# Expert tiles of 256 rows, weights fetched per tile, attention weights in eight pieces, operands on 512 bytes

## The edit

Expert tiles have 256 rows (23 tiles). `W1` is no longer kept for all experts: each tile's own comes from HBM into one of two buffers, is split by ScalarE and VectorE into high and low parts, and so are the turned rows; the first product is five fp32r matmuls per 128 columns of F in place of two in float32. `b1` becomes the bias of Gelu. `wz` comes in eight pieces in steps 3 to 10, split by ScalarE and VectorE in steps 6 to 13; GpSimd has no part in it. The zero fill of the tail of `sorted_x` is 256 rows in place of 39 x 128. Tensors and parts of regions start at multiples of 128 bytes within regions and of 1,024 bytes for the large ones, by padding.

```diff
-TILES = TOK // P + EXPERTS - 1
-ROOM = TOK + P
-SLOTS = EXPERTS * ROOM + TILES * P
+TT = 2 * P
+TILES = TOK // TT + EXPERTS - 1
+ROOM = TOK + TT
+SLOTS = EXPERTS * ROOM + TT
...
+LINE = 32
+LEFT, RIGHT = 4128, 57336
+
+
+def up_to(words, multiple):
+
+    return -(-words // multiple) * multiple
...
     def take(self, *shape):
         n = int(np.prod(shape))
+        if n >= LINE:
+            self.at = up_to(self.at, LINE)
...
-        keep = region("keep", 10316 + TILES + EXPERTS - SEQS * RD + SEQS * EXPERTS)
+        KEEP = 10316 + 2 * LINE + TILES + EXPERTS - SEQS * RD + SEQS * EXPERTS
+        keep = region("keep", up_to(LEFT + KEEP, 256) - LEFT)
...
-        k.turned = region("turned", 2 * SEQS * (S + 1))
+        TURNED = up_to(2 * SEQS * (S + 1), 256)
+        k.turned = region("turned", TURNED)
...
+            both.enter_context(nc.sbuf_tensor("right_edge", [P, RIGHT % 256], F32, side="right"))
+            WZP = up_to(WZ, 256)
+            k.wz = both.enter_context(nc.sbuf_tensor("wz_high_and_b", [P, 2, WZP], F32R, side="right"))[:, :, 0:WZ]
...
-        k.rd = region("router_rows", SEQS * RD).take(SEQS, RD)
+        at = up_to(LEFT + keep.size, LINE // 4) + TURNED
+        k.rd = region("router_rows", up_to(at + SEQS * RD, 256) - at).take(SEQS, RD)
...
+    def load_rows(eng, row, r):
+
+        rows = k.sorted_x[bass.ds(row, TT), :].rearrange("(p a) d -> p a d", a=2)
+        eng.dma_start(k.xr[:, r, :, 0:D], rows).then_inc(k.x_dma[r], 16)
+        eng.dma_start(k.xr[:, r, :, D:2 * P], rows[:, :, DA:D]).then_inc(k.x_dma[r], 16)
+
+    def load_weights(eng, e, r):
+
+        eng.dma_start(k.raw[:, r, 0, :], A["w1a_e"][:, e, :]).then_inc(k.raw_dma[r], 16)
+        for half in range(2):
+            eng.dma_start(k.raw[DB * half:DB * (half + 1), r, 1, 0:F0], A["w1b_e"][:, e, :]).then_inc(k.raw_dma[r], 16)
...
+            for t, j, b in steps(sp, TILES, 1, 2, HEAD):
+                if live(t, 0, TILES, 2):
+                    e = expert(sp, t)
+                    wait(sp, w_low, 2 * t - 2)
+                    k.load_weights(sp, e, j)
+                    row = sp.value_load(k.tile_row[0:1, bass.ds(t, 1)], min_val=0, max_val=SLOTS - TT)
+                    wait(sp, t_in, t - 1)
+                    k.load_rows(sp, row, j)
+                i, cols = piece(t)
+                if i is not None:
+                    sp.dma_start(k.raw_a[:, cols], A["wz"][0:DA, cols]).then_inc(k.wz_in, 16)
+                    sp.dma_start(k.raw_b[0:DB, cols], A["wz"][DA:D, cols]).then_inc(k.wz_in, 16)
+                    sp.dma_start(k.raw_b[DB:P, cols], A["wz"][DA:D, cols]).then_inc(k.wz_in, 16)
...
-                        pe.matmul(o, w1a[:, m], xt[:, r, 0, :], start=True, stop=False)
-                        mm = pe.matmul(o, w1b[0:DB1, m], xt[0:DB1, r, 1, :], start=False, stop=True)
...
+                        pe.matmul(o, ws[:, r, 0, m], xt[:, r, AH, :], start=True, stop=False)
+                        pe.matmul(o, ws[:, r, 0, m], xt[:, r, AL, :], start=False, stop=False)
+                        pe.matmul(o, ws[:, r, 2, m], xt[:, r, AH, :], start=False, stop=False)
+                        pe.matmul(o, ws[:, r, 1, m], xt[:, r, BH, :], start=False, stop=False)
+                        mm = pe.matmul(o, ws[:, r, 1, m], xt[:, r, BL, :], start=False, stop=True)
...
+                    act.copy(ws[:, j, 0, :], raw[:, j, 0, 0:F0]).then_inc(w_high, 1)
+                    act.copy(ws[:, j, 1, :], raw[:, j, 1, 0:F0]).then_inc(w_high, 1)
...
+                i, cols = piece(t - 3) if isinstance(t, int) else (None, None)
+                if i is not None:
+                    act.wait_ge(k.wz_in, 48 * (i + 1))
+                    act.copy(k.wz[:, 0, cols], k.raw_a[:, cols]).then_inc(wz_high, 1)
+                    act.copy(k.wz[:, 1, cols], k.raw_b[:, cols]).then_inc(wz_high, 1)
...
+                    dve.wait_ge(w_high, 3 * t + 3)
+                    dve.tensor_tensor(ws[:, j, 2, :], raw[:, j, 0, 0:F0], ws[:, j, 0, :], ALU.subtract).then_inc(w_low, 1)
```

More of the change, by code:

```diff
@@ L71, in live, with steps @@
     return not isinstance(step, int) or first <= step - lag < n
-def steps(eng, n, depth, unroll):
-    head = -(-(depth + 3) // unroll)
+def steps(eng, n, depth, unroll, head=None):
+    head = head or -(-(depth + 3) // unroll)
     for t in range(head * unroll):
@@ L82, in steps @@
             yield b * unroll + j, j, b
-    for t in range(n, n + depth):
+    for t in range(n // unroll * unroll, n + depth):
         yield t, t % unroll, t // unroll
+LINE = 32
+LEFT, RIGHT = 4128, 57336
+def up_to(words, multiple):
+    return -(-words // multiple) * multiple
 class Region:
@@ L164, in tower @@
         with ExitStack() as left:
-            k.wide = Region(left.enter_context(nc.sbuf_tensor(
-                "wide", [P, 2 * EXPERTS * F0 + EXPERTS * FC * D], F32)), 2 * EXPERTS * F0 + EXPERTS * FC * D)
+            WIDE = EXPERTS * FC * D + 2 * 2 * (F0 + FC) + EXPERTS * D + 2 * FC
+            WIDE = up_to(WIDE, 256)
+            k.wide = Region(left.enter_context(nc.sbuf_tensor("wide", [P, WIDE], F32)), WIDE)
             with ExitStack() as right:
@@ L174, in tower @@
             both = ctx.enter_context(ExitStack())
[L175 to L179, removed]
+            both.enter_context(nc.sbuf_tensor("right_edge", [P, RIGHT % 256], F32, side="right"))
+            WZP = up_to(WZ, 256)
+            k.wz = both.enter_context(nc.sbuf_tensor("wz_high_and_b", [P, 2, WZP], F32R, side="right"))[:, :, 0:WZ]
+            k.raw_a = both.enter_context(nc.sbuf_tensor("wz_a", [P, WZP], F32, side="right"))
+            with nc.sbuf_tensor("wz_b", [P, WZP], F32, side="right") as raw_b:
+                k.raw_b = raw_b[:, 0:WZ]
+            k.wz_low = both.enter_context(nc.sbuf_tensor("wz_low", [P, WZP], F32R, side="right"))[:, 0:WZ]
+            k.we_split = left.enter_context(nc.sbuf_tensor("expert_w1_split", [P, 2, 3, F0], F32R))
+            k.x_split = left.enter_context(nc.sbuf_tensor("expert_rows_split", [P, 2, 4, TT], F32R))
             experts(nc, k, A)
-        k.rd = region("router_rows", SEQS * RD).take(SEQS, RD)
+        at = up_to(LEFT + keep.size, LINE // 4) + TURNED
+        k.rd = region("router_rows", up_to(at + SEQS * RD, 256) - at).take(SEQS, RD)
         attend(nc, k, A, both)
@@ L487, in _, with routing @@
             dve.tensor_copy(k.mix[0:DB1, 1, :], bank[1][0:DB1, 0:DL]).then_inc(mix_out, 1)
-def routing(k, b2_e):
+def routing(k, load_weights):
     lg = k.logits
     tile_no = k.consts[0:1, P + EXPERTS:P + EXPERTS + TILES]
-    w = k.turned.again(3 * D)
+    w = k.turned.again(2 * 2 * 2 * P)
     mx, total, low, ex = w.take(SEQS), w.take(SEQS), w.take(SEQS, EXPERTS), w.take(SEQS, EXPERTS)
@@ L499, in routing @@
     cmp, skips = w.take(TILES, EXPERTS)[0:1], w.take(TILES, EXPERTS)[0:1]
-    te, row = w.take(TILES)[0:1], w.take(TILES)[0:1]
-    zeros = w.take(D)
+    te, row, at = (w.take(TILES)[0:1] for _ in range(3))
+    zeros = w.take(2 * D)
     sem = k.sem
     did, exp_done, filled = sem("r_did"), sem("r_exp"), sem("r_filled")
-    FILLS, TILES_KNOWN, SHIFTED = 2, 15, 17
-    B2_AT = 5760
+    FILLS, TILES_KNOWN, SHIFTED = 2, 16, 18
     def fill(eng, experts_here):
@@ L510, in fill @@
             row = eng.value_load(k.fill_row[0:1, e:e + 1], min_val=e * ROOM, max_val=e * ROOM + TOK)
-            eng.dma_start(k.sorted_x[bass.ds(row, P), :], zeros).then_inc(filled, 16)
+            eng.dma_start(k.sorted_x[bass.ds(row, TT), :].rearrange("(p a) d -> p (a d)", a=2), zeros
+                          ).then_inc(filled, 16)
     def on_sync(sp):
-        sp.wait_ge(k.kept, SEQS)
-        k.b2 = k.turned.again(B2_AT).take(EXPERTS, D)
-        sp.dma_start(k.b2, b2_e.partition_broadcast(P)).then_inc(k.b2_in, 16)
         fill(sp, range(0, EXPERTS, 2))
@@ L519, in on_sync @@
         sp.wait_ge(did, TILES_KNOWN)
+        e = [sp.value_load(k.tile_expert[0:1, t:t + 1], min_val=0, max_val=EXPERTS - 1) for t in range(2)]
+        load_weights(sp, e[0], 0)
         sp.wait_ge(k.scattered, 16 * SEQS)
-        for t in range(3):
-            row = sp.value_load(k.tile_row[0:1, t:t + 1], min_val=0, max_val=SLOTS - P)
-            sp.dma_start(k.xr[:, t, :], k.sorted_x[bass.ds(row, P), :]).then_inc(k.x_dma[t], 16)
+        for t in range(2):
+            row = sp.value_load(k.tile_row[0:1, t:t + 1], min_val=0, max_val=SLOTS - TT)
+            k.load_rows(sp, row, t)
+        load_weights(sp, e[1], 1)
     def on_scalar(act):
@@ L558, in on_vector @@
         then(dve.tensor_reduce(row, skips, X, ALU.add))
-        then(dve.scalar_tensor_tensor(k.tile_row[0:1], tile_no, float(P), row, ALU.mult, ALU.add), False)
+        then(dve.scalar_tensor_tensor(at, tile_no, float(TT), row, ALU.mult, ALU.add))
+        then(dve.tensor_scalar(k.tile_row[0:1], at, float(EXPERTS * ROOM), None, ALU.min), False)
         assert count[0] == TILES_KNOWN
@@ L564, in on_vector @@
         then(dve.tensor_tensor(start, end_e, tiles_f, ALU.subtract))
```

(149 more changed lines are left out.)

42 lines of the change are left out of this document (10 added, 32 removed).

## The computation

```python
logits = xt @ Ws + bs
probs = softmax(logits)
routes, prob_max = argmax(probs), max(probs)
h = gelu(einsum('td,edf->etf', xt, W1) + b1[:, None, :])   # E=8, D=192, F=768
y = einsum('etf,efd->etd', h, W2) + b2[:, None, :]
out = take_along_axis(y, routes[None, :, None], axis=0)[0] * prob_max[:, None]
# then, on the layer-normed h, 16 heads of
qe = einsum('bsd,hed->bhse', e_s, Wqk); scores = einsum('bqd,bhkd->bhqk', e_s, qe)
# softmax over q, values by Wvk, and a last layer 192 -> 768 -> 192 with three low-rank experts
```

## The kernel as it stood

| what | us |
|---|---|
| runs | 1060.69, 1065.84, 1068.26 |
| profiled execution, own time | 1060.84 |
| span of its profile | 1059.0 |
| TensorE busy (share of span) | 976.4 (92%) |
| VectorE busy | 642.0 (61%) |
| ScalarE busy | 598.3 (56%) |
| GpSimd busy | 222.3 (21%) |
| expert stage, first transpose to last bias add | 210.28 to 415.29 |
| attention and last layer | 425.47 to the end |

### One profiled run, no edit

One profiled execution on the slowest core, in us unless ns is written; L12 is line 12 of the kernel. 1 busy time (PEld: TensorE's weight loads), 2 busy tenths in 40 slices (PEclk: granted clock), 3 DMA queues, 4 the chain that ended last, 5 costly groups with the idle time before them and its releaser, 6 DMA issues. The chain is left out here.

```text
span 1059.0 us, 24653 instructions
## 1 busy us (share of the span) xinstructions
PE 976.4 (92%) x7410; PEld 888.0 (84%) x7411; DVE 642.0 (61%) x1725; ACT 598.3 (56%) x2089; POOL 222.3 (21%) x407
## 2 busy tenths in 40 slices
PE   7989999179999996899999999999999999679998
PEld 6879888179999996788788888888989898469997
DVE  3835666532111111677878778778788776577765
ACT  2534444233434341576877777777777777575552
POOL 6513556542000001426111111111111110200000
PEclk9999999588999999899999999999999999879999
DMA  7778001351111110102000000000000000000001
GB/s 191 211 259 248 22 26 61 94 145 35 41 41 41 41 37 30 35 20 58 2 2 0 0 0 0 0 0 0 0 0 0 0 1 2 1 1 31 31 23 38
DMA packets 37373, 46.70 MB, mean 44 GB/s; under 512 B 5220, under 2 KB 33086, under 8 KB 36546
## 3 DMA queue, kind: packets, MB, share of 16 engines
q1 hardware_dynamic: 25362, 31.27, 9.7%
q0 software_dynamic: 4608, 9.44, 3.2%
q10 hardware_dynamic: 7344, 5.25, 1.6%
HBM read 28.11 MB, written 14.75 MB: 40 GB/s over the span
## 5 line engine op out<-in xcount | busy, mean ns | idle before, releaser
L1202 ACT ACTIVATE wz_a<-bank,attend_free 128x128 f32<-128x128 f32 x512 | 181.4, 367 | 112.2 <-DVE attend_free L1326 110.7
L1326 DVE TENSOR_REDUCE attend_free<-bank 128x4 f32<-128x512 f32 x128 | 88.0, 689 | 48.5 <-PE bank L1120 44.5
L1130 PE MATMUL bank<-tokens_turned,wz_high_and_b 128*128 128x256 f32 x384 | 108.3, 282 | 0.9 <-DVE tokens_turned L1365 0.9
L1132 PE MATMUL bank<-tokens_turned,wz_low 128*128 128x256 f32 x384 | 108.6, 283 | 0.0
L1131 PE MATMUL bank<-tokens_turned,wz_high_and_b 128*128 128x256 f32 x384 | 108.0, 281 | 0.0
L1133 PE MATMUL bank<-tokens_turned,wz_high_and_b 128*128 128x256 f32 x384 | 107.6, 280 | 0.0
L1134 PE MATMUL bank<-tokens_turned,wz_high_and_b 128*128 128x256 f32 x384 | 107.1, 279 | 0.0
L945 ACT ACTIVATE turned<-bank 128x384 f32<-128x384 f32 x78 | 37.4, 491 | 119.6 <-PE bank L916 119.6
L1202 ACT ACTIVATION_READ_ACCUMULATOR wz_a<-bank,attend_free 128x1 f32 x512 | 104.5, 204 | 0.0
L915 PE MATMUL bank<-turned 128*128 128x128 f32 x468 | 93.7, 282 | 8.2 <-issue 5.0
L916 PE MATMUL bank<-turned 65*128 65x128 f32 x468 | 93.1, 281 | 0.0
(11 more groups left out here) (313 smaller groups left out, 2689.1 us busy)
## 6 DMA issues: line engine op xcount, KB each, us to landing
wide<-in_w_e SPq DMA_DIRECT2D x4, 1152.0 KB
sorted_x<-wide SPq DMA_DIRECT2D x1, 3744.0 KB, 13.3
turned<-sorted_x SPq DMA_DIRECT2D x39, 96.0 KB, 1.9
sorted_y<-turned ACTq DMA_DIRECT2D x39, 96.0 KB, 1.6
wide<-in_w_e SPq DMA_DIRECT2D x4, 768.0 KB
out<-forward_free SPq DMA_DIRECT2D x32, 96.0 KB, 1.6
keep<-rows SPq DMA_DIRECT2D x16, 189.0 KB
wz_a<-in_wz SPq DMA_DIRECT2D x1, 1632.0 KB, 7.6
```

The costliest lines, as they stand in the source:

```text
L1130: pe.matmul(o, wz[:, 0, m], src[:, AH, :], start=True, stop=False)
L1132: pe.matmul(o, wz_low[:, m], src[:, AH, :], start=False, stop=False)
L1202: ins = act.activation(probs[:, par, a, :], bank[i][:, S * p:S * (p + 1)], ACT.Exp, bias=neg[:, par, a:a + 1], accum_out=sums[:, par, a:a ...
L1326: dve.tensor_reduce(neg[:, par, HP * odd:HP * (odd + 1)], bank[odd][:, :].rearrange("p (a b) -> p a b", a=HP), X, ALU.max, negate=True).th ...
```

## On the chip

About level: a run takes 0.39% less time than it did.

The changed kernel takes 1058.58 us (median of 20 runs, 1055.36 to 1062.5), the kernel before 1062.49 us beside it (median of 20, 1057.39 to 1068.26 but for one slow run of 1637.85, which the ratio leaves out); the ratio is 0.9961 with a 95% interval from 0.9947 to 0.9976. The forecast was 1044 us with a range from 1020 to 1066, so four fifths of the gain that it named did not come.

The account below looks back on a forecast made before the run. TensorE was taken to bound the expert stage, and the attention to run it without gaps. From 1065.8 us, 5 us for the expert stage and 17 us for aligned operand starts came off, giving 1044 us, range 1020 to 1066.

Parts of the forecast that it names:

- the step that credited the padding with 17 us: Attention and last stage: aligned operand starts give back up to 19 us plus a few; 17 us taken in all.
- the expert sum: Expert stage: 23 tiles of 256 rows at 7.87 us make 181 us against 189 us, 8 us less.
- the rival of 2 us lost in each of ten tiles: Expert stage: weight fetches and pieces delay TensorE, operand starts matter nothing; about 1081 us; slower by over 1% had 0.12.
- the 5 to 6 estimated: Expert stage: ScalarE busy 5 to 6 us of each 7.87 us tile, so it stays behind TensorE.
- the 2.0 MB a tile: Expert stage: DMA moves about 2.0 MB per tile while pieces come, near 263 GB/s, yet stays behind TensorE.
- The term of 5 us for the stage: Expert stage: net gain of 5 us, from 8 us less in tiles and about 3 us given back.
- the sum of 39 equal tiles: Expert stage of the kernel before: 39 tiles, one every 4.85 us, make 189 us.
- 3 us for filling and draining: Expert stage: filling and draining a pipeline of longer tiles gives about 3 us of the gain back.

## Review

### Why the prediction was wrong

The forecast was 1044 us, 21.8 below the 1065.8 it started from; the change moved 1062.49 to 1058.58 us, 3.9 us. The main cause of the miss is the step that credited the padding with 17 us. It had argued that the attention's single-pass matmuls of 256 columns, spaced 0.117 us, ran 5% behind the expert stage's 0.111 us per half because of where the operands start. The padding did the opposite: the spacing went from 0.1174 to 0.1197 us and the attention became 5.3 us longer. With all padding taken out of the changed kernel the spacing was 0.1174 us again, 64 steps of the attention took 4.4 us less, and the kernel took 1053.88 us, ratio to the kernel before 0.9907 [0.9883, 0.9930] against 0.9961 [0.9947, 0.9976] with it. So the padding gave back none of the 17 us and cost 4.4 us by the traces; the ratios, of two sessions, say 5.7. The 0.111 us was another kind of matmul (a half of a float32 product over 128 columns) and not a measure of what an aligned fp32r matmul would take.

The loss hangs on the place of the attention's weights: with only these unpadded the spacing was 0.1173 us and the ratio 0.9911 [0.9885, 0.9938]. Moving them 32 bytes off their place while leaving them padded gave 0.1184 us, about half-way, so both the starts and the wider pitch seem to count; how TensorE comes to lose 2.3 ns per matmul there stays open.

Tile by tile the expert sum was right in kind and near in size. It named 7.87 us for a tile of 256 rows and 8 us gained over the stage; the trace has 7.93 us, and 23 x 7.93 against 39 x 4.85 is 6.8 us. That it came so near is in part luck: the first product took 3.73 us and not 3.5, the second 3.77 and not 3.9. ScalarE and the transfers stayed behind TensorE as forecast: the period does not move while the attention's weights come in pieces, so the rival of 2 us lost in each of ten tiles did not happen. ScalarE was busy for 31.95 of 50 us there, 5.1 us per tile, within the 5 to 6 estimated. The transfers were less than the 2.0 MB a tile that were named, at 202 GB/s 1.6 MB, and the busiest of the 40 slices before reads 259 GB/s, not 263.

The term of 5 us for the stage missed two things of opposite sign. First, the kernel before had a stall that the sum of 39 equal tiles left out: GpSimd's subtraction of 7.07 us, a part of the weight splitting that the change takes off GpSimd, kept VectorE's copy of the tile's weights busy for 6.95 us in place of 0.56, TensorE stood still for 5.0 us, and its granted clock then read 0.76 over 10 us. One tile took 12.62 us where the others took 4.85. With the subtractions of the kernel before cut in eight pieces, that tile took 4.85 us and the one ahead of it, beside a cast on GpSimd, 5.63; the clock stayed full, and the kernel took 1055.95 us against 1063.54, ratio 0.9933 [0.9906, 0.9960]. The Trainium skill ("SBUF — State Buffer", section "SBUF: two separate sides") says that a VectorE instruction in a two-port mode and a GpSimd instruction share a port pair as an exclusive lock: whichever starts first holds it for its whole instruction while the other blocks. By that, the trace agrees in time: the copy ended 0.42 us after the subtraction that had started ahead of it (231.73 + 7.07 = 238.80, 232.27 + 6.95 = 239.22), the next copy 0.42 us after the second subtraction, and pieces let it through in 1.15 us. In which mode the copy ran no row shows.

Second, the start. The forecast had 3 us for filling and draining; the first transpose alone came 4.3 us later after the linear attention. At the end of routing SyncE issues rows and weights of two tiles; its last issue ended at 217.14 us, and ScalarE and TensorE, which had waited for the entry of the stage, began at 217.88 and 217.91. With the second tile's transfers moved into the expert stage, 10.44 us from the last row transfer to the first transpose became 7.13, and the ratio to the kernel before was 0.9909 [0.9882, 0.9937], of which the trace explains 3.3 us.

Put together from the traces: 6.8 us from the product and 7.8 from the stall that went, less 4.3 at the start, 1.4 in filling and draining, 5.3 in the attention and 1.1 in the passage to it and behind it, leaves 2.5 us. The medians show 3.9 (1062.49 - 1058.58); what the other 1.4 us are was not traced. The profiled execution shows no gain because 3.4 us more went before the end of the linear attention, where its granted clock read 0.58 from 70 to 80 us; two other executions with the same instructions there read 1.00.

### What to carry to other kernels

Before crediting an engine with a stage's period, look for the one step that breaks it: a sum of equal steps hides a single stall, and here taking that stall out of the kernel before was worth as much as the whole change. A spacing above what the column count suggests is no proof of a cause; a price for alignment needs two rows of the same instruction that differ in it. And where stages are divided by an entry that all engines share, what one queue issues at the end of the stage before can hold up all of them.

### What the runs showed of the hardware

Placing the fp32r weights on 512 bytes with a padded pitch made matmuls of 256 columns slower, 0.1197 against 0.1173 to 0.1174 us (each the mean of 960), while those of 512 columns showed no step with it, 0.235 to 0.237 us in all runs. The Trainium skill ("TensorE: Matmul & The Clock Gate", section "Back-to-back issue gap") gives N / 2.4 + 2.5 ns for an isolated warm matmul, an estimate of 109 ns for 256 columns; every spacing here lies above that, and the measurement decides.

A VectorE copy that begins beside a long GpSimd instruction shows as busy until 0.42 us after that instruction ends: so it was beside subtractions of 7.07 and 7.30 us and a cast of 2.90 us. No idle time and no releaser names this wait; TensorE's own row behind it reads "issue".

An engine that is busy for less than a stage's period can still cost a great deal when it stops TensorE once: behind the 5.0 us of standstill the clock was in part at 1.2 GHz (0.76 over 10 us), and the step grew by 7.8 us.
